# Softmax weights on one engine, and the loads of x on ScalarE's queue

## The diff under test

All eight blocks of softmax weights go to GpSimd, which signals one semaphore. The loads of the next x, the loads of the residual's x and the stores of x1 move from SyncE's program, where they stood between fills, into ScalarE's, between its copies; the places move too: the four loads of x from blocks 3 and 4 to blocks 2 and 3, the stores of x1 from block 5 to block 4. SyncE keeps the fills, the first image's load, the modes and the tail.

```diff
-PLACE_X = {(3, 0): 0, (3, 2): 1, (4, 0): 2, (4, 1): 3}
-WD = 3
...
@@ SyncE, for each fill (blk, ph)
                         fill(b, blk, ph)
                         if twice and blk == 6 and ph == 0:
                             store_xf(b - 2)
-                        if more and (blk, ph) in PLACE_X:
-                            next_x(b + 1, PLACE_X[blk, ph])
-                        if before and blk == 3 and ph in (1, 3):
-                            load_res(b - 1, ph // 2)
-                        if before and blk == 5:
-                            store_x1(b - 1, ph)
@@ GpSimd
-                    .then_inc(s_attn_p, 1)
+                    .then_inc(s_attn, 1)
...
-                    for f in range(WD, NF):
+                    for f in range(NF):
                         weights(b - 1, f)
@@ ScalarE
+            def next_x(n, q):
+                act.wait_ge(s_d1, 2 * n)
+                apart(act)
+                act.wait_ge(s_p1, 2 * n)
+                load_x(n, q)
+
+            def load_res(n, k):
+                if k == 0:
+                    act.wait_ge(s_lo1, min(NPH * (n + 2), NPH * B))
+                else:
+                    act.wait_ge(s_rc, n + 1)
+                frm = x[n, CB * 4 * k:CB * 4 * (k + 1)].rearrange("c h w -> h c w")
+                act.dma_start(res_half[k].rearrange("p (c w) -> p c w", w=W), frm).then_inc(s_xr[k], 16)
+
+            def store_x1(n, k):
+                act.wait_ge(s_x1_ev, NF * n + 2 * (k + 1))
+                at = k * (C * W // 4)
...
+                act.dma_start(dst, sc[:, at:at + C * W // 4]).then_inc(s_x1_st, 16)
...
                 rows_out_q(n + 2, b, 2, True)
+                if before:
+                    load_res(b - 1, 0)
+                if more:
+                    next_x(b + 1, 0)
                 rows_out_b(n + 2, b, 2, True)
...
+                first_q(n + 3)
+                if before:
+                    load_res(b - 1, 1)
+                if more:
+                    next_x(b + 1, 1)
+                first_b(n + 3)
+                if more:
+                    next_x(b + 1, 2)
+                rows_out_q(n + 3, b, 3, True)
+                if more:
+                    next_x(b + 1, 3)
+                rows_out_b(n + 3, b, 3, True)
+
+                first_q(n + 4)
+                if before:
+                    store_x1(b - 1, 0)
+                first_b(n + 4)
+                if before:
+                    store_x1(b - 1, 1)
+                rows_out_q(n + 4, b, 4, True)
+                if before:
+                    store_x1(b - 1, 2)
+                rows_out_b(n + 4, b, 4, True)
+                if before:
+                    store_x1(b - 1, 3)
@@ VectorE
                 sums_q(n + 3)
-                if before:
-                    softmax_weights(b - 1, 0, WD)
                 sums_b(n + 3)
                 if before:
                     residual(b - 1)
...
-            softmax_weights(B - 1, 0, WD)
             residual(B - 1)
@@ TensorE, attend
                 for f in range(NF):
-                    if f < WD:
-                        pe.wait_ge(s_attn, WD * n + f + 1)
-                    else:
-                        pe.wait_ge(s_attn_p, (NF - WD) * n + f - WD + 1)
+                    pe.wait_ge(s_attn, NF * n + f + 1)
```

More of the change, by code:

```diff
@@ L191, in build @@
         s_attn = sem("s_attn")
-        s_attn_p = sem("s_attn_p")
         s_v2 = sem("s_v2")
@@ L291, in load_x @@
                 sp.dma_start(xin[q:P:SH, at:at + hi - lo, :], frm).then_inc(s_xin, 16)
[L293 to L297, removed]
             def fill(b, blk, ph):
@@ L323, in load_res @@
                 sp.dma_start(res_half[k].rearrange("p (c w) -> p c w", w=W), frm).then_inc(s_xr[k], 16)
[L325 to L330, removed]
             def store_xf(n):
@@ L637, in expo, with load_x @@
                     act.activation(v, v, ACT.Exp, scale=dsc[:, 3:4].bitcast(F32)).then_inc(s_exp, 1)
+            def load_x(n, q):
+                lo, hi = max(0, q * QROWS - HALO), min(H, (q + 1) * QROWS + HALO)
+                at = lo - (q * QROWS - HALO)
+                if isinstance(n, int):
+                    frm = x[n, :, lo:hi, :]
+                else:
+                    frm = x[bass.ds(n, 1), :, lo:hi, :].rearrange("a c h w -> (a c) h w")
+                act.dma_start(xin[q:P:SH, at:at + hi - lo, :], frm).then_inc(s_xin, 16)
+            def next_x(n, q):
[6 more added lines that the diff above has]
+                    act.wait_ge(s_lo1, min(NPH * (n + 2), NPH * B))
+                else:
+                    act.wait_ge(s_rc, n + 1)
[4 more added lines that the diff above has]
+                at = k * (C * W // 4)
+                dst = x1d[n, :, at:at + C * W // 4] if isinstance(n, int) else \
+                    x1d[bass.ds(n, 1), :, at:at + C * W // 4].rearrange("a p n -> (a p) n")
+                act.dma_start(dst, sc[:, at:at + C * W // 4]).then_inc(s_x1_st, 16)
             def rows_out1(n, f):
@@ L1060, in _ @@
             low_edge(0)
[L1062 to L1067, removed]
             def negate(u):
```

## The program it belongs to

```python
def block(x):
    h = group_norm(x)                                  # 16 groups
    q, k, v = (conv3x3(h, w) + b for w, b in qkv)
    bias = conv7x7(h, wb) + bb
    attn = einsum('bchw,bcjw->bchj', q, k) / 16 + bias
    a = softmax(attn, axis=1)                          # over the 32 channels
    x1 = x + einsum('bchw,bcjw->bchj', v, a)
    y = rfft2(group_norm(x1))
    return x1 + irfft2(mix_lowest_16x16_modes(y))
```

## Where the time went without the edit

| | us |
|---|---|
| median of 3 runs (2461.93 to 2477.34) | 2466.88 |
| profiled execution, its time | 2484.58 |
| profiled execution, its span | 2482.8 |
| PE busy (89% of the span) | 2211.4 |
| DVE busy (67%) | 1654.6 |
| ACT busy (39%) | 958.2 |
| POOL busy (17%) | 429.2 |

### One profiled run, no edit

The page is one execution under the profiler, slowest core; times in us unless marked ns, Lnnn a source line. Parts: engine busy times, 40 slices in busy tenths (PEclk is TensorE's granted clock), DMA queues, the critical chain, the costliest instruction groups (busy, mean ns, idle before and its releaser), DMA issues.

```text
span 2482.8 us, 104145 instructions
## 1 busy us (share of the span) xinstructions
PE 2211.4 (89%) x48272; PEld 2108.7 (85%) x48272; DVE 1654.6 (67%) x2710; ACT 958.2 (39%) x1409; POOL 429.2 (17%) x341
## 2 busy tenths in 40 slices
PE   1899999999999999999999999999999999446986
PEld 0899999999999989899999999999999999445543
DVE  5348686758686867768676868686868684535544
ACT  1344444344343434344344444434444343100542
POOL 2021222212111211212122222221212120200000
PEclk6999999999999999999999999999999999757888
DMA  2656566656656474837475656665656656386699
GB/s 74 235 200 236 209 228 219 233 197 218 234 189 244 182 255 173 287 147 288 164 249 207 235 214 233 221 237 201 235 219 226 237 198 226 89 196 218 208 350 303
DMA packets 211467, 540.77 MB, mean 218 GB/s; under 512 B 47008, under 2 KB 115296, under 8 KB 206560
## 3 DMA queue, kind: packets, MB, share of 16 engines
q1 hardware_dynamic: 211040, 534.19, 62.0%
HBM read 118.90 MB, written 69.21 MB: 76 GB/s over the span
## 4 chain that ended last, share of the span: by engine, by line
PE 71%; DMA 8%; DVE 8%; issue 5%; SPq 4%; ACT 1%; POOL 1%; DVEq 0%; ACTq 0%; POOLq 0%
PE ps L1263 35%; PE ps L1229 19%; PE ps L1305 5%; PE ps L1278 4%; DMA xin<-in_x 3%; PE ps L1294 3%; PE ps L1428 2%; PE ps L1316 2%; DMA xin<-mixed_scratch 2%; DVE st L806 2%; SPq L314 1%; DMA dd<-src 1%; DVE st L955 1%; DMA qkvb<-in_wmix_sw 1%; SPq L446 1%
## 5 line engine op out<-in xcount | busy, mean ns | idle before, releaser
L1229 PE MATMUL ps<-wqg_h,dd 128*128 128x96 f16 x4096 | 560.0, 208 | 52.6 <-DMA dd<-src 32.7
L1263 PE MATMUL ps<-wbo_s,dd 128*128 128x96 f16 (+2 forms) x5120 | 577.5, 198 | 19.1 <-issue 19.1
L1263 PE MATMUL ps<-wbo_l,dd 128*128 128x96 f16 (+2 forms) x5120 | 577.4, 198 | 10.1 <-issue 10.1
L1263 PE MATMUL ps<-wbo_h,dd 128*128 128x96 f16 (+2 forms) x5120 | 577.8, 198 | 0.1
L1229 PE MATMUL ps<-wqg_s,dd 128*128 128x96 f16 x4096 | 560.1, 208 | 11.0 <-issue 11.0
L1229 PE MATMUL ps<-wqg_l,dd 128*128 128x96 f16 x4096 | 560.0, 208 | 0.2 <-issue 0.2
L1263 PEld LDWEIGHTS ps<-wbo_s,dd 128*128 128x128 f16 x5120 | 474.3, 98 | 21.6 <-issue 21.6
L1263 PEld LDWEIGHTS ps<-wbo_l,dd 128*128 128x128 f16 x5120 | 471.9, 98 | 11.3 <-issue 11.3
L1263 PEld LDWEIGHTS ps<-wbo_h,dd 128*128 128x128 f16 x5120 | 479.3, 98 | 0.0
L1229 PEld LDWEIGHTS ps<-wqg_h,dd 128*128 128x128 f16 x4096 | 413.1, 101 | 44.7 <-issue 44.5
L1263 PE MATMUL ps<-wbe_h,dd 128*128 128x64 f16 (+1 forms) x5120 | 437.6, 186 | 2.8 <-issue 2.8
(11 more groups left out here) (143 smaller groups left out, 3829.7 us busy)
## 6 DMA issues: line engine op xcount, KB each, us to landing
dd<-src SPq DMA_DIRECT2D x512, 660.0 KB, 4.8
x_scratch<-sc SPq DMA_DIRECT2D x60, 512.0 KB, 6.1
xin<-in_x SPq DMA_DIRECT2D x32, 608.0 KB, 6.7
xin<-in_x SPq DMA_DIRECT2D x32, 560.0 KB, 7.1
qkvb<-x_scratch SPq DMA_DIRECT2D x8, 2048.0 KB, 10.5
out<-qkvb SPq DMA_DIRECT2D x16, 1024.0 KB, 10.7
src<-x_scratch SPq DMA_DIRECT2D x4, 2048.0 KB, 12.4
out<-src SPq DMA_DIRECT2D x8, 1024.0 KB, 10.0
```

Source lines behind the costliest of these rows:

```text
L1229: last = mm(ps[:, 2 * k + j, i * T3:(i + 1) * T3], dd[:, at + t:at + t + W], wqg[part][:, ph, :], start=(ph == 1 and i + part == 0), stop= ...
L1263: last = mm(dst, dd[:, at + t:at + t + W], mov, start=start, stop=True, skip_group_check=True)
```

## Expected

The prediction took TensorE to bound the main loop, busy nine tenths or more of nearly every slice. About half of 17.4 us of its waits would go: 2466.9 - 8 = 2459 us, between 2442 and 2482.

## Timing with the edit

The kernel now needs 4.0% more time.

The changed kernel took 2570.2 us (median of 4 runs, 2566.38 to 2572.4), the kernel before 2472.11 us beside it; the ratio is 1.0399, with a 95% interval of 1.0363 to 1.0435. It is slower by 98 us.

A forecast was written before the change was run, and what follows sets the result against it.

The forecast's parts named there:

- x arrives a block earlier: Main loop: with x's loads off SyncE's queue, ending most of the group-norm mean's 7.4 us wait for the statistics of x.
- the 7.4 us: TensorE's loop wait of the next image's mean for the statistics of x: 23.7 less the longest single wait, 16.3 us.
- ScalarE can pay ten issues an image: ScalarE is 39% busy, and its copies have two or three us of slack before TensorE needs them.
- The strongest way to the other side: Two 0.74 us issues an image delay ScalarE's copies; TensorE waits 22 us, giving 2489 us; slower by over 1%: chance 0.10.
- TensorE should not wait for the weights: Attention: GpSimd delivers a weight block each 1.28 us, faster than the attention matmuls take one, 2.0 us.
- the fills go out earlier: SyncE's queue: without issues of 0.74 to 1.52 us between fills, part of the 5.0 us wait for fills ends.
- TensorE's 5.0 us of waiting for them: The convolutions' loop wait for fills: 32.7 us less the longest single wait, 27.7 us.
- each wait's longest single case: The longest single wait of each kind, 31.8, 27.7 and 16.3 us, taken to lie in the head or the tail.
- the three waits: TensorE's loop waits: attention for the residual step 5.0, convolutions for fills 5.0, mean for statistics of x 7.4 us.
- 17.4: Us left in the loop for TensorE's waits on the residual step, fills and statistics together; about half counted as won.

## Review

### Why the prediction was wrong

The main cause of the measured 98 us is where one load was put: the fourth load of the next image's x went behind a ScalarE copy that waits for TensorE to finish its attention. With that load alone put ahead of the copy the changed kernel took 2466.7 us instead of 2570.2; with nothing but that load made late, the kernel before took 2566.2 us instead of 2472.0.

The forecast was 2459 us, between 2442 and 2482. Point by point:

- **That x arrives a block earlier, which should end most of the 7.4 us** for which TensorE's group-norm mean of the next image waits for the statistics of x. This is the step that failed. I compared block numbers in two programs as if they ran at the same time. SyncE's program runs about a block ahead of TensorE, since the fill for a block waits only for the same buffer's bias convolution in the block before. Its "block 4" load was issued while TensorE was in block 3, during the attention, 10.4 us after VectorE began the softmax's reciprocal. ScalarE's "block 3" load stands among copies of TensorE's results, and was issued 22.0 us after it. So x was complete later, not earlier: its statistics began 26.3 us after the reciprocal (1207.66), against 18.3 us (1158.48). Over 14 images of each trace the statistics began 23.4 to 26.7 us after it, against 18.3 to 20.8 us, so about 5 us later. The mean's wait rose from 23.7 to 80.8 us.
- **That ScalarE can pay ten issues an image, as its copies have slack.** For the copies this held: with the fourth load put ahead, ScalarE idled 5.92 us around an issue of 5.05 us in the image looked at, and the kernel still took 2466.7 us. But I asked only whether the issues hold up the copies, not whether a copy holds up an issue. ScalarE idled 13.94 us in front of the copy that the fourth load stood behind, and the trace of the kernel before already had 12.97 us in front of that copy. The Trainium skill, "PSUM — Partial Sum Buffer", section "Engine vs sequencer instructions", calls ScalarE's queue strict FIFO. The trace agrees in so far as a wait holds up what stands behind it: the load goes out at 1203.37, after the copy that starts at 1202.26, though loads one to three, which wait for the same two semaphores, had gone out from 1178.23 to 1188.04. It does not wait for all work ahead of it to run: the second copy that the program has ahead of it starts only at 1203.90.
- **The strongest way to the other side, 22 us for issues that delay ScalarE's copies,** had the wrong mechanism. It missed also what a wait costs behind it: after the mean's wait, some 4.5 us, the granted clock was 0.61 to 0.79 for the next 7.5 us, and with the load ahead of the copy 1.00. PE's busy time was 37.0 us longer for the same instructions, beside 62.1 us of waiting. As far as single traces tell, that is no fixed price: with only that load late in the kernel before, PE was busy 4.5 us longer beside 58.9 us of waiting, with a granted clock of 0.57 to 0.78 behind the wait. The clock falls elsewhere too, as to 0.50 from 1185 to 1190 us in the kernel before; from 300 to 1940 us it averaged 0.98 there, 0.98 with only the load late, and 0.96 in the changed kernel.
- **That TensorE should not wait for the weights.** Nearly right, for a wrong reason: with the weights alone moved, the kernel took 2476.0 us, 0.27% over the kernel before (0.04 to 0.5%), and in the changed kernel TensorE waited for weights for 1.8 us from 300 us to the loop's end. But GpSimd isn't faster than the attention. It takes 1.27 us a block; the 2.0 us in the chain are for 16 matmul records, and an image has 64 for eight blocks, so a block of attention takes about 1.0 us. The weights come in time as GpSimd begins earlier, at 1182.36, where the attention begins at 1188.52. Freeing VectorE bought nothing either.
- **That the fills go out earlier, which should end part of TensorE's 5.0 us of waiting for them.** This came true, but was worth 2.0 us: that much of the wait for fills stood behind the first 300 us, and none of it is listed there any more; over the whole span it is 34.1 us against 32.7, 27.7 of them one wait at the start. The move also cost something that I had put at nothing. The second of the residual's two loads, now on ScalarE's queue next to loads of x, landed 13.9 us after issue instead of 9.9 (medians), and the attention waited 21.1 us longer for the residual. While it was in flight the DMA engines were busy all the time (share 1.03, 379 GB/s, from 1188 to 1197 us), as they had been with one queue in the attention of the kernel before (1.02, 364 GB/s). The Trainium skill, "DMA: Bandwidth & Descriptors", section "Issuing engines are not separate DMA queues", says that transfers started by different engines run on the same 16 DMA engines and interleave, and only issue time is saved. The trace agrees: 379 GB/s on two queues are hardly more than 364 on one. The larger loads of x, too, took longer to land, 11.3 against 6.7 us, the smaller ones not, 6.0 against 7.1. With the residual's loads put back on SyncE's queue alone the kernel took 2549.6 us, 20.6 us less, and the residual's wait fell from 23.7 to 9.0 us in the loop, though the load still took 13.2 us to land. So the queue alone does not explain the slower landing.
- **That each wait's longest single case lies outside the loop's steady part** was right: between 300 us and the loop's end the longest of the three was 1.6 us. But what could be won was mis-sized: the three waits came to 10.4 us there (4.2, 2.0 and 4.2), not 17.4.

What stays open: with the fourth load ahead, the changed kernel is 0.44% faster than the kernel before (0.2 to 0.68%) although its attention waits some 21 us more in the loop for the residual. Idle time of TensorE without a releaser before the q, k, v convolutions fell from 27.1 to 1.5 us there. These gaps are not waits for fills: most stand inside a convolution, where the program waits for nothing, and from image to image they move on by three matmuls (12, 15 and 18 matmuls in, at 745, 876 and 1010 us). Nor are they merely covered by the residual's longer wait: with the residual's loads back on SyncE's queue they were 10.4 us while that wait was 9.0 us. They shrink as loads leave SyncE's queue, and with the weights alone moved they stay at 27.9 us; what causes them was not tested.

### What to carry to other kernels

Where a transfer is moved into another engine's program, place it by time, not by block number: find in the trace when it was issued, and which instruction of the new engine stands at that moment. An engine with much idle time is a poor place for an issue if its idle time is spent in front of an instruction that waits for the bottleneck; put the issue ahead of that instruction. And where TensorE gets a new wait, read the granted clock behind it and PE's busy time as well: here 62 us of waiting came with 37 us of longer busy time, and with the same load late in the kernel before 59 us came with 4.5.

### What the runs showed of the hardware

An issue is not a fixed cost. A load of x took 0.53 to 1.35 us to issue on SyncE's queue between fills in the image looked at, and on ScalarE's queue 2.21 and 4.65 us when it came right behind a residual's load, 0.48 us when it stood alone; ScalarE idled 1.70 and 5.51 us around the two long ones. With the fourth load ahead of the copy the kernel could afford it.

After the mean's wait of 2.5 to 5.5 us the granted clock was 0.57 to 0.79 over the next 7.5 us, between the levels of 1.2 and 2.4 GHz, in each of 15 images of the three kernels whose fourth load was late; TensorE started 124 to 155 matmuls there, instead of 192 to 198 at full clock with the load ahead. The mean granted clock from 300 to 1940 us was nevertheless 0.98 in two of the three, as in the kernel before.
